# Local attention's lead-in rearranged, and the first units of cross-attention reordered, in a four-part attention and feed-forward kernel

### What does this kernel compute?

```python
x = x + _L0_xattn_ref(_layernorm(x), ctx, ...)   # local attention, window of 16
x = x + _L0_ffn_ref(_layernorm(x), ...)          # gated feed-forward, 1376 inner
x = x + _L1_xattn_ref(_layernorm(x), ctx, ctx, pos, mask, ...)   # 32 heads, 8 kv heads
x = x + _L1_ffn_ref(_layernorm(x), ...)          # 8 experts, the best 2 for a token
```

```python
q = _pointwise(Wq, bq, x); k = _pointwise(Wk, bk, cond); v = _pointwise(Wv, bv, cond)
k_win = k[:, :, idx]; v_win = v[:, :, idx]       # 16 neighbours of a position
attn = softmax(dots(q, k_win) * scale)           # 8 heads of 8 channels
out = _pointwise(Wo, bo, attn @ v_win)
```

### What does the change do?

In the lead-in:

- the four weights are loaded from ScalarE's queue, the biases still from SyncE's, the context of tiles 0 and 1 and the input of tiles 2 and 3 directly behind them; the input of tiles 4 to 7 is a load of its own;
- `WARM_UP` is 3, was 7;
- ScalarE does a small copy at the start, so its table is loaded there; it also makes the four head-masked `wo`, which VectorE made;
- k of tile 0 goes to bank 6 (`KEY_BANK[0]`), so that it need not wait until ScalarE has read q from `PJ`;
- `wa_xn` of tile 0 is made ahead of the copies of the weights;
- tiles 2 and 3 are a norm group of their own, made before the masked copies; tiles 4 to 7 are the third group; `normalise(2)` moves from stage 3 to stage 1;
- the masked copies of tile 0 are 3 on ScalarE, 4 on VectorE, 1 on GpSimd;
- the `stay_busy` products are placed anew.

In stages 32 and up, `norm.transpose` comes behind the output projection and the head outputs. In cross-attention, the weight splits that stood in units 0 and 1 ahead of `root` are moved: the last two `wo` chunks go from the end of unit 0 to unit 1 behind its `root`, and the first four chunks of the next group come two at a time at the end of units 2 and 3.

```diff
-WARM_UP = 7
+WARM_UP = 3
...
+        KEY_BANK = [sh.PS[:, 6, :], PJ]
+        LOADS = {"x": ((0, FIRST), (FIRST, 2 * FIRST), (2 * FIRST, TT)), "ctx": ((0, FIRST), (FIRST, TT))}
...
-                for i, w in enumerate(("Wq", "Wk", "Wv", "Wo")):
-                    sp.dma_start(wrow[:, i, :], d["L0_" + w]).then_inc(S["loaded"], 16)
...
-                    nc.tensor.matmul(PJ, wT[:, which, :], ctx, start=True, stop=True).then_inc(done, 1)
+                    nc.tensor.matmul(KEY_BANK[t > 0], wT[:, which, :], ctx, start=True, stop=True).then_inc(done, 1)
...
+                statistics(range(FIRST))
+                vec.wait_ge(S["rstd"], 1)
+                normalise(0, 0)
...
                 normalise(1, 1)
+                statistics(range(FIRST, 2 * FIRST))
                 vec.wait_ge(S["q_biased"], 1)
-                for h in range(3, 6):
+                for h in range(3, 7):
...
-                for h in range(HH):
-                    last = nc.vector.tensor_scalar(wo[:, h, :], wT[:, 3, :], hh4[:, h:h + 1], None, ALU.mult)
...
+                    if n == 1:
+                        vec.wait_ge(S["rstd"], 2)
+                        normalise(2, slot)
                     if n == 2:
                         later_variances()
-                    if n == 3:
-                        vec.wait_ge(S["rstd"], 2)
-                        normalise(2, slot)
...
+                for i, w in enumerate(("Wq", "Wk", "Wv", "Wo")):
+                    act.dma_start(wrow[:, i, :], d["L0_" + w]).then_inc(S["loaded"], 16)
+                act.wait_ge(S["power_set"], 1)
+                nc.scalar.activation(su[:, 0, 0:TT], sh.inverse_root[:], ACT.Copy)
...
+                for h in range(HH):
+                    last = nc.scalar.activation(wo[:, h, :], wT[:, 3, :], ACT.Copy, scale=hh4[:, h:h + 1])
...
+                    if n >= UNITS and q == 2 and live(t - 2, TT - 1):
+                        pe.wait_ge(norm.low_done, t - 1)
+                        norm.transpose(pe, t - 2, u // 4, PJ)
...
+                    if not past and n == 1:
+                        first_wo_low(range(2, EC))
...
-                    if not past and n == 0:
-                        first_wo_low(range(2, EC))
-                    if not past and n == 1:
-                        weights_low(0, 0, 0)
-                        weights_low(1, 1, 0)
+                    if not past and n in (2, 3):
+                        for k in range(2 * n - 4, 2 * n - 2):
+                            weights_low(k, k, 0)
```

More of the change, by code:

```diff
@@ L519, in _, with statistics, normalise @@
             def _(vec):
-                def statistics(k, tiles):
+                def statistics(tiles):
                     norm_stats(nc, vec, sh.X, tiles, stats, mv, veps, S["stats"], S["aggr"], S["veps"], x_loaded)
-                    vec.wait_ge(S["rstd"], k)
-                statistics(1, range(FIRST))
+                def normalise(t, slot):
+                    if not isinstance(t, int) or t >= 2:
+                        vec.wait_ge(S["q_mm"], t - 1)
+                    one = bass.ds(t, 1)
+                    nc.vector.tensor_scalar(xn[:, slot:slot + 1, :], sh.X[:, one, :], mv[:, one, 0], rstd[:, one],
+                                            ALU.subtract, ALU.mult).then_inc(S["normed"], 1)
+                statistics(range(FIRST))
+                vec.wait_ge(S["rstd"], 1)
+                normalise(0, 0)
                 vec.wait_ge(S["const_loaded"], 16)
@@ L556, in later_variances @@
                 def later_variances():
-                    for k in range(FIRST, TT):
+                    for k in range(2 * FIRST, TT):
                         vec.wait_ge(S["stats"], k + 1)
@@ L658, in _ @@
                                       band.unsqueeze(1).broadcast_to([P, 256 // BLK, BLK])).then_inc(S["masks_ready"], 1)
+                inverse_deviations(2, range(FIRST, 2 * FIRST))
                 gp.wait_ge(S["q_biased"], 1)
-                for h in range(6, WH):
+                for h in range(7, WH):
                     last = nc.gpsimd.tensor_scalar(qx[:, 0, :, h, :], qp[:].rearrange("p (k t) -> p k t", t=BLK), hm[:, h:h + 1],
@@ L692, in step @@
                     if n == 2:
-                        inverse_deviations(2, range(FIRST, TT))
+                        inverse_deviations(3, range(2 * FIRST, TT))
                 unrolled(gp, step, *STEPS)
@@ L1425, in step @@
                         first_wo_high(range(2, EC))
-                    elif not past and n == 1:
-                        weights_high(0, 0, 0)
-                        weights_high(1, 1, 0)
-                    else:
+                    elif not past and n in (2, 3):
+                        for k in range(2 * n - 4, 2 * n - 2):
+                            weights_high(k, k, 0)
+                    elif past or n != 1:
                         weights_high(n, u, g)
@@ L1553, in step @@
                                                 ALU.mult).then_inc(S["probs"], 1)
-                    if past or n not in range(2):
+                    if past or n not in range(4):
                         weights_low(n, u, g)
```

49 lines of the change are left out of this document (25 added, 24 removed).

### Where does the old version spend its time?

The page is one execution under the profiler, slowest core; times in us unless marked ns, Lnnn a source line. Parts: engine busy times, 40 slices in busy tenths (PEclk is TensorE's granted clock), DMA queues, the critical chain, the costliest instruction groups (busy, mean ns, idle before and its releaser), DMA issues. The chain is left out here.

```text
span 1131.0 us, 23724 instructions
## 1 busy us (share of the span) xinstructions
PE 1037.8 (92%) x9042; PEld 860.1 (76%) x9042; DVE 658.2 (58%) x1355; ACT 343.7 (30%) x812; POOL 516.2 (46%) x595
## 2 busy tenths in 40 slices
PE   7799988999999889999999999999999999746993
PEld 3576767888887778888888888888888888634782
DVE  4899973554444665655665565555666566741324
ACT  2566643222222332222222222222222221211331
POOL 3556531522222454445454454544544442247745
PEclk9899999999999889999999999999999999877997
DMA  7100006736350020111101110111110100036768
GB/s 237 23 4 4 4 3 177 252 149 238 135 199 24 29 75 29 47 29 55 31 29 48 29 48 28 29 49 36 41 36 28 29 10 1 1 146 209 248 203 263
DMA packets 51805, 92.05 MB, mean 81 GB/s; under 512 B 10748, under 2 KB 24316, under 8 KB 51260
## 3 DMA queue, kind: packets, MB, share of 16 engines
q1 hardware_dynamic: 42108, 69.13, 19.0%
q10 hardware_dynamic: 6624, 12.06, 3.1%
q0 software_dynamic: 2976, 9.44, 2.5%
HBM read 77.25 MB, written 36.18 MB: 100 GB/s over the span
## 5 line engine op out<-in xcount | busy, mean ns | idle before, releaser
L121 PE MATMUL PS<-NTh,W 128*128 128x256 f32 (+2 forms) x688 | 217.2, 316 | 0.1
L122 PE MATMUL PS<-NTl,W 128*128 128x256 f32 (+2 forms) x688 | 214.3, 311 | 0.0
L123 PE MATMUL PS<-NTh,W 128*128 128x256 f32 (+2 forms) x688 | 214.2, 311 | 0.0
L122 PEld LDWEIGHTS PS<-NTl,W 128*128 128x128 f32 (+1 forms) x688 | 131.8, 192 | 6.9
L123 PEld LDWEIGHTS PS<-NTh,W 128*128 128x128 f32 (+1 forms) x688 | 129.6, 188 | 8.4
L121 PEld LDWEIGHTS PS<-NTh,W 128*128 128x128 f32 (+1 forms) x688 | 130.0, 189 | 7.5 <-issue 0.4
L1525 POOL TENSOR_TENSOR W<-ca_raw,W 128x512 fp32r<-128x512 f32 x64 | 82.6, 1292 | 109.3 <-ACT W L1372 109.3
L1463 DVE TENSOR_REDUCE ca_su<-room 128x4 f32<-128x256 f32 x64 | 26.9, 420 | 154.3 <-ACT room L1397 154.3
L1492 DVE TENSOR_TENSOR room<-PS,ca_sinT 64x512 f32<-64x512 f32 (+1 forms) x192 | 115.1, 599 | 2.6
L121 PE MATMUL PS<-W,ca_aTh 128*128 128x512 f32 x256 | 106.8, 417 | 3.2 <-DVE X L1480 3.1
L122 PE MATMUL PS<-W,ca_aTh 128*128 128x512 f32 x256 | 101.3, 396 | 0.0
(11 more groups left out here) (255 smaller groups left out, 2331.2 us busy)
## 6 DMA issues: line engine op xcount, KB each, us to landing
ca_raw<-in_L_Wq SPq DMA_DIRECT2D x32, 256.0 KB, 2.8
ca_raw<-in_L_Wo SPq DMA_DIRECT2D x32, 256.0 KB, 2.6
rf_raw<-in_experts SPq DMA_DIRECT2D x28, 256.0 KB, 3.6
room<-slots ACTq DMA_DIRECT2D x23, 256.0 KB, 3.3
outs<-room ACTq DMA_DIRECT2D x23, 256.0 KB, 3.5
outs<-blank SPq DMA_DIRECT2D x11, 512.0 KB, 9.3
room<-in_L_Wg SPq DMA_DIRECT2D x10, 256.0 KB, 2.6
room<-in_L_Wu SPq DMA_DIRECT2D x10, 256.0 KB, 2.9
```

What stands on the lines that cost most here:

```text
L121: nc.tensor.matmul(out, l_hi, r_hi, start=first, stop=False)
L122: nc.tensor.matmul(out, l_hi, r_lo, start=False, stop=False)
L123: return nc.tensor.matmul(out, l_lo, r_hi, start=False, stop=last)
```

### How long did it take before?

| | us |
|---|---|
| median of 3 runs | 1128.04 |
| the runs | 1125.22 to 1128.35 |
| the profiled execution | 1132.8 |
| its span, first instruction to last | 1131.0 |

### What was expected?

TensorE was taken as the bound in cross-attention, with waits in four stretches. Savings of 5.4 + 3.5 + 2.1 + 2.2 = 13.2 us, from 1132.8 and less 4.8 to the median, gave 1115 us, range 1110.5 to 1121.5.

### Faster or slower?

Change in run time: -1.1%.

The changed kernel takes 1114.74 us (median of 4 runs, 1111.87 to 1115.34); the kernel before, on the same chip, 1127.26. The ratio is 0.9886 (95% interval 0.9863 to 0.9909), so 12.9 us less, with 10.3 to 15.4 in the interval. In a second comparison on one chip (5 runs against 17) the ratio was 0.9858 (0.9835 to 0.9881), 16.0 us less. 13.2 had been predicted. The four places where TensorE waited all gave.

A forecast was written before the change was run, and what follows sets the result against it.

The forecast's parts named there:

- The four places where TensorE waited: Lead-in, stages 3 and 4 (4.82 us), end of local attention (2.72), unit 2 of cross-attention (2.16); each priced apart.
- Lead-in: Start to first scores: shorter warm-up and new order bring the scores to 16.7 from 22.08, saving 5.4 us.
- I take half: Lead-in: tile 0's q product assumed at half clock, 2.05 us, from 9.9 to 11.95.
- the 15.2 given for full clock: Lead-in: first scores at 15.2, saving 6.9 us, if the clock is full from 9.9 on.
- Stages 1 to 4: Local attention: earlier norm work brings the scores to 36.5 from 40.37, saving 3.5 us; bounds 2.3 and 4.2.
- End of local attention: Stage 34: output projection runs in the wait for a normalised tile, saving 2.1 us (1.5 to 2.3).
- Cross-attention: Units 1 and 2: powers no longer behind weight splits, saving 2.2 us; bounds 0 and 3.9.
- the 0.7 taken off: Cross-attention unit 3: two splits ahead of the softmax product make TensorE wait, giving 0.7 us back.
- The sum: Whole kernel: 5.4 + 3.5 + 2.1 + 2.2 = 13.2 us saved.
- The clock stays low: Rival, 0.18: half clock to the first scores; lead-in gives 2.6, stages 2.3, 9.2 us in all, 1119.
- Splits only move the wait: Rival, 0.10: late splits in units 2 and 3 hold GpSimd; cross-attention gives nothing or loses 2, 1117 to 1119.
- Slower: Rival, 0.04: less warm-up lets the clock fall where TensorE is the bound; 1 us of work costs 0.83 more.

The follow-up runs named there:

- the further version: Changed kernel with 2 warm-up products, tile 0's eighth masked q copy on VectorE, first four chunks' splits behind units 0 and 1's softmax products: 1115.9 us, ratio 0.9894.

### Why was the prediction right, step by step?

**Lead-in: 5.4 predicted, 6.4 measured** (22.3 to 15.96, means of two and of four traces; 7.6 between the first two). The order on TensorE came as written: zeros until 6.55 (6.5), weights there, q behind the copies at 9.35 (9.9), k behind q, scores at 14.48 (16.7). The term that was off is "I take half" for the q product. It took 1.13; q with bias was there at 11.27 (12.8), and ScalarE's masked copies ended at 13.89 (16.3). The scores come 0.7 ahead of the 15.2 given for full clock, 0.55 of it because q starts that much earlier. What they wait for is another than written: TensorE's own queue was through at 13.91, and GpSimd's masked copy ended last, at 14.43. The prediction had put that copy at 14.8 and not last, and had left out the power of tiles 2 and 3 (11.58 to 12.72), which now stands ahead of it. Of the parts, taken back one at a time, the shorter warm-up is worth 3.0, the weights' queue 1.0, the table load 0.6 and k's bank 0.6; the norm group costs 0.55. The remaining 1.7 us, masks and order on VectorE, were not taken apart. The 22.3 is itself a mean of 23.29 and 21.34, and which of the two a run gets is chance.

**Stages 1 to 4: 3.5 predicted, 4.4 measured** (18.29 to 13.9; 4.7 in three traces, 3.5 in one). The mechanism came as written. The first scores are 7.60 us earlier than in the first trace of before, and with that shift TensorE's wait for ScalarE's masked copies ends at 27.63 + 7.60 = 35.23, where the prediction had 35.25. What was mis-sized is the way from there to the scores: with full clock it is 0.9 us, not 1.2, and the scores themselves are shorter. In the one trace with 3.5 these products ran at half clock, as they did in both traces of before. So at the same clock the part is worth 3.5, the size predicted, and the rest is the clock's. The group costs something in the lead-in, too, which the sum had hidden under the wait for q: without it the first unit is at 15.4, with it at 15.96. Net it is worth 3.8, or 3.0 at the same clock.

**End of local attention: 2.1 predicted, 2.9 measured.** The step was right and its term a little large. At the same clock it gives 1.7, since a wait of 1.00 for `wa_pt` took part of the place of the 2.72. The other 1.2 us come with half-clock stretches, which the term did not count: between the 32nd unit and the gated block's first sum the four traces with the old order have 3.4 us of it, or 6.8, the ten with the new order 0 to 6.8, 2.0 in the mean. In two of the four it comes directly behind the wait of 2.7 us. That the order does this, and not chance, is not shown.

**Cross-attention: 2.2 predicted, 2.8 measured.** The powers come directly behind the sums, the waits fall from 2.16 to 0.81, and 0.19 + 0.54 for the softmax product stand against the 0.7 taken off. At the same clock the order is worth 2.3. The prediction's terms, 2.65 less 0.7, are 1.95 (by its rows 2.73 less 0.7, 2.0); the step from there to 2.2 is not worked out, and can only be a share of the half-clock stretch that it names.

**The sum** of the stretches is 16.4, above the 13.2; the two comparisons of runs give 12.9 and 16.0, each +- 2.5. So that the first comparison came within 0.3 us of the prediction is luck: the mechanisms were right, the sum was low by about 3 us in the traces, and two of its four terms fit to 0.1 us only at equal clock. The two traces differ by 18.4, since that of before was 4.8 above its median: 2.0 of it lay in the lead-in, 1.0 in slower zeros and 1.0 in the half clock of the first q product. The routed block varies from 160.7 to 165.6 us in these traces, by more than any part of the change but the lead-in.

**The rivals.** "The clock stays low" did not happen here, but its mechanism exists: with two products the first unit came 2.3 us later. "Splits only move the wait" holds for the further version alone, not for the change. TensorE's bound stretch was not slower (109.0 to 109.7 us of local attention and 179.4 to 179.6 in the gated block in all kernels but the one with the weights on SP, which took 111.3). In that one the clock was half for the first 3.3 us of the stretch, with TensorE busy throughout, which by that row is worth about 1.6 of the 2 us:

```profile
31.70:35.00 3.30, 3.30 (x69) 0.50 0.00 0
```

That is the cost that the rival "Slower" named, at a small size.

By the Trainium skill (TensorE: Matmul & The Clock Gate, What's actually happening) the products that run slow vary from run to run; the traces agree, in 2.05 and 1.10 us for the same q product of the same kernel.

### What carries over to other kernels?

Price a wait at the engine that waits, then look for what stands next in each of the others' queues: the terms held where that was done, and where it wasn't (the power ahead of GpSimd's masked copy) another engine than the one priced ended last. Where single executions vary as much as a part is worth, split the trace at fixed landmarks and compare stretches over several traces; they told 3 us apart where medians of two to six runs did not always. Before an edit is credited with a stretch, compare traces that had the same clock in it: about 2.6 of the 16.4 us here went with the clock. A shorter warm-up pays only as long as the products behind it still find the full clock: three did here, two did not.

### What did the runs show of the hardware that was not expected?

**A granted clock of 1.00 at the start of a trace need not be the clock.** The kernel with two products, windows of 5 us (TensorE busy, granted clock, DMA share, GB/s):

```profile
5.00:10.00 5.00, 3.76 (x22) 1.00 1.00 342
10.00:15.00 5.00, 5.00 (x8) 1.00 1.03 375
```

The windows say 1.00 through 15 us, yet two passes of the q product took 1.92 us there, and from 14.28 on 1.02. The trace holds no clock record before 14.22 us, and time without a record counts as 1.00 in a window. The first record, full clock from 14.22, fits the products. In the changed kernel the first record is at 6.13 us; its six warm-up passes took 0.87 us each (5.20), and what follows ran at twice that speed. At the start read the products' own times.

**A half-clock stretch at a block's entry costs 2 us and comes or not in the same kernel.** The changed kernel in its first trace, then in its second:

```profile
160.00:165.00 5.00, 4.38 (x15) 0.50 1.16 229
```

```profile
160.00:165.00 5.00, 3.00 (x21) 1.00 0.98 254
```

From the 32nd unit to the gated block's first sum they took 42.05 and 39.97; up to the last output product of local attention they are alike (17.8 and 17.9).

**VectorE's masked copies slow down beside GpSimd's.** Five took 2.07 us with no copy on GpSimd (the kernel with two products), each 0.48. Four took 1.67 us where GpSimd's copy began 0.6 us before they ended. With GpSimd's copy beside all four (the kernel with the late table load; VectorE first, then GpSimd) they took 2.45, two of them 0.91 and 0.82 each:

```profile
13.01 2.45 DVE L553 TENSOR_SCALAR wa_qx<-wa_qp,const 128x512 f32<-128x512 f32 x4 [1.08 <-ACT wa_qp L712]
```

```profile
13.08 2.11 POOL L672 TENSOR_SCALAR wa_qx<-wa_qp,const 128x512 f32<-128x512 f32 x1 [0.36 <-ACT wa_qp L712]
```
